# Thirteen static expert tiles and level 0's weight splits on GpSimd in a GNN and mixture-of-experts kernel

## The edit

The unrolled tiles go from 10 to 13, and a loop over single tiles inside a branch handles any further ones; the slots go from 20 to 18. The difference of W0's halves and the three w_lo subtractions of level 0 move from VectorE to GpSimd, around GpSimd's calculation of flags and ahead of its issue of the bf DMA. ScalarE zeroes two of the three blocks of a_hi at first and the third later, and writes edge_nat from lo_nat ahead of iota_lo.

```diff
-MAX_PAIRS = MAX_TILES // 2
-SLOT_TILES = 2 * (MAX_PAIRS + 2)
+SLOT_TILES = MAX_TILES + 1
-FIXED = -(-2 * NODES // P)
+FIXED = (2 * NODES + EXPERTS * P // 2) // P
...
+            pool.wait_ge(w_in[0], 32)
+            chain(pool.tensor_tensor(w_stage[:, 0, :, :], w_stage[:, 0, :, :], w_stage[:, 1, :, :], ALU.subtract))
+            pool.sem_inc(w_diffed, 1)
+            chain(w_lower(0))
+            chain(w_lower(1))
+            pool.sem_inc(w_split, 1)
             pool.wait_ge(span_read, 2)
             pool.wait_ge(max_read, 2)
...
+            chain(w_lower(2))
+            pool.sem_inc(w_split, 1)
             pool.wait_ge(xn_ready, NT)
             pool.dma_start(x_sb[:], bf.unsqueeze(0).unsqueeze(0).broadcast_to((P, NT, D)), accum_op=ALU.add)\
...
-                if AHEAD + s < FIXED + 4:
-                    gather((AHEAD + s) % (FIXED + 2), row_of[:, AHEAD + s:AHEAD + s + 1])
-
-            more = pairs(pool)
-            is_odd = odd_tile(pool)
...
+                if AHEAD + s < FIXED:
+                    gather(AHEAD + s, row_of[:, AHEAD + s:AHEAD + s + 1])
+
+            with pool.If(rest_of_tiles(pool) > 0):
+                with pool.Fori(0, rest_of_tiles(pool, 1)) as i:
+                    s = i + FIXED
+                    pool.wait_ge(y_ready, s)
+                    pool.wait_ge(scattered, s * 16)
...
-            act.activation(a_hi[:, 2:, :], ident[:, 0:1].unsqueeze(2).broadcast_to((P, NT - 2, AW)), ACT.Copy,
-                           scale=0.0).then_inc(a_zeroed, 1)
+            def zero_upper(a, b):
...
+            zero_upper(2, NT - 1)
...
+            act.wait_ge(edge_lo_done, 1)
+            act.copy(edge_nat[:, 0, :, :], lo_nat[:]).then_inc(edge_nat_done, 1)
             act.wait_ge(consts, 2)
             act.copy(iota_lo[:], count_lo[:].unsqueeze(2).broadcast_to((P, P, CT))).then_inc(tables, 1)
-            act.wait_ge(edge_lo_done, 1)
-            act.copy(edge_nat[:, 0, :, :], lo_nat[:]).then_inc(edge_nat_done, 1)
...
             key_table(1)
+            zero_upper(NT - 1, NT).then_inc(a_zeroed, 1)
...
             hot_pair(4)
-            dve.wait_ge(w_in[0], 32)
-            dve.tensor_tensor(w_stage[:, 0, :, :], w_stage[:, 0, :, :], w_stage[:, 1, :, :], ALU.subtract)\
-                .then_inc(w_diffed, 1)
             hot_pair(5)
...
-            w_lower(0)
             hot_pair(8)
-            w_lower(1).then_inc(w_split, 1)
...
-            w_lower(2).then_inc(w_split, 1)
...
-            more = pairs(pe)
-            with pe.Fori(0, more) as p:
-                for h in range(2):
-                    s = p * 2 + (FIXED + h)
-                    e_up = expert_of(pe, s + 1)
-                    e_down = expert_of(pe, s)
-                    transpose_h(s, h)
-                    up(s + 1, 1 - h, e_up)
-                    transpose_x(h, p + 1)
+            with pe.If(rest_of_tiles(pe) > 0):
+                with pe.Fori(0, rest_of_tiles(pe, 1)) as i:
```

More of the change, by code:

```diff
@@ L86 @@
 MAX_TILES = (2 * NODES + EXPERTS * (P - 1)) // P
-MAX_PAIRS = MAX_TILES // 2
-SLOT_TILES = 2 * (MAX_PAIRS + 2)
+SLOT_TILES = MAX_TILES + 1
 SPARE = NODES
-FIXED = -(-2 * NODES // P)
+FIXED = (2 * NODES + EXPERTS * P // 2) // P
 AHEAD = 5
-assert FIXED % 4 == 2 and SPARE + P <= NPAD + P
+assert AHEAD < FIXED < MAX_TILES and FIXED % 4 == 1 and SPARE + P <= NPAD + P
 def build(nc, x, src, dst, W, B, Wf, bf, Wg, bg, W1, b1, W2, b2, out):
@@ L227, in build @@
         owner_i = sb("owner_i", [1, SLOT_TILES + 1], i32, ffn)
-        pairs_i = sb("pairs_i", [1, 2], i32, ffn)
         iota_p = sb("iota_p", [P, P], f32, ffn)
@@ L231, in build @@
         x2_f = sb("x2_f", [P, NT, D], f32, ffn)
-        xg = sb("xg", [P, FIXED + 2, D], f32, ffn)
-        row_put = sb("row_put", [P, 2], i32, ffn)
-        row_get = sb("row_get", [P, 2], i32, ffn)
+        xg = sb("xg", [P, FIXED, D], f32, ffn)
+        row_get = sb("row_get", [P, 1], i32, ffn)
         xt = sb("xt", [P, KC, 2 * P], f32, ffn)
@@ L346, in build @@
         get_taken = sem("get_taken")
-        put_taken = sem("put_taken")
-        x_got = [sem(f"x_got{b}") for b in range(FIXED + 2)]
+        x_got = [sem(f"x_got{b}") for b in range(FIXED)]
         x_t_done = sem("x_t_done")
@@ L407, in gather_ps, with rest_of_tiles @@
             return (bank[0], g_ps[1])[h][:, 0:D].rearrange("p (k s) -> p k s", k=KC)
[L409 to L413, removed]
+        def rest_of_tiles(eng, least=0):
+            return eng.value_load(owner_i[0:1, SLOT_TILES:SLOT_TILES + 1], min_val=least, max_val=MAX_TILES - FIXED)
         def experts_of(kind, a, b):
@@ L521, in _ @@
             sp.dma_start(x2_rows[NPAD:, :], x2_f[:, 0, :]).then_inc(x2_stored, 16)
-            sp.wait_ge(experts_ready, 2)
-            more = pairs(sp)
-            is_odd = odd_tile(sp)
-            for h in range(2):
-                sp.wait_ge(x_got[h], more * 16 + 16)
-            sp.wait_ge(scattered, more * 32 + is_odd * 16 + FIXED * 16)
+            sp.wait_ge(experts_ready, 1)
+            rest = rest_of_tiles(sp)
+            sp.wait_ge(scattered, rest * 16 + FIXED * 16)
             sp.sem_inc(all_scattered, 1)
@@ L590, in split_weights, with w_lower @@
                 pool.sem_inc(w_split, 1)
+            def w_lower(i):
+                pool.wait_ge(w_hi_done, i + 1)
+                return pool.tensor_tensor(w_lo[:, 0, :, i * D:(i + 1) * D], w_stage[:, (1, 0, 2)[i], :, :],
+                                          w_hi[:, 0, :, i * D:(i + 1) * D].bitcast(f32), ALU.subtract)
+            pool.wait_ge(w_in[0], 32)
[4 more added lines that the diff above has]
+            pool.sem_inc(w_split, 1)
             pool.wait_ge(span_read, 2)
@@ L665, in _ @@
                 scatter(s % 4, row_of[:, s:s + 1])
-                if AHEAD + s < FIXED + 4:
-                    gather((AHEAD + s) % (FIXED + 2), row_of[:, AHEAD + s:AHEAD + s + 1])
-            more = pairs(pool)
-            is_odd = odd_tile(pool)
[L672 to L685, removed]
-                    s = p * 2 + (FIXED + h)
[L687 to L691, removed]
+                if AHEAD + s < FIXED:
[5 more added lines that the diff above has]
+                    pool.wait_ge(scattered, s * 16)
+                    pool.tensor_copy(row_get[:], row_of[:, ds(s, 1)]).then_inc(get_taken, 1)
+                    pool.wait_ge(get_taken, i + 1)
                     pool.sem_inc(pool_turn, 1)
-                    gather(h, row_get[:, h:h + 1])
-            with pool.If(is_odd > 0):
-                late_scatter(more * 2 + FIXED, 0, more * 2 + 1)
+                    gather(0, row_get[:])
+                    pool.wait_ge(y_ready, s + 1)
+                    pool.sem_inc(pool_turn, 1)
+                    scatter(0, row_get[:])
         @block.scalar
@@ L701, in _ @@
             act.activation(std[:], ident[:, 0:NT], ACT.Sqrt)
-            act.activation(a_hi[:, 2:, :], ident[:, 0:1].unsqueeze(2).broadcast_to((P, NT - 2, AW)), ACT.Copy,
-                           scale=0.0).then_inc(a_zeroed, 1)
+            def zero_upper(a, b):
+                return act.activation(a_hi[:, a:b, :], ident[:, 0:1].unsqueeze(2).broadcast_to((P, b - a, AW)), ACT.Copy,
+                                      scale=0.0)
+            zero_upper(2, NT - 1)
             def key_table(g):
@@ L930, in _ @@
                 h_transposed(s)
[L931 to L937, removed]
+                if s + 2 < FIXED:
+                    x_transposed(s + 2, s % 2)
+                if s + 1 < FIXED:
+                    gelu(s + 1, (s + 1) % 2)
+            act.wait_ge(experts_ready, 1)
+            with act.If(rest_of_tiles(act) > 0):
+                with act.Fori(0, rest_of_tiles(act, 1)) as i:
+                    s = i + FIXED
+                    x_transposed(s, 0)
+                    gelu(s, 0)
                     h_transposed(s)
[L939 to L942, removed]
         @block.vector
@@ L1314, in _ @@
             mark(dve.tensor_scalar(owner[:, 0:SLOT_TILES], owner[:, 0:SLOT_TILES], float(EXPERTS - 1), None, ALU.min))
-            mark(dve.tensor_scalar(owner[:, SLOT_TILES:], owner[:, SLOT_TILES:], 2.0, None, ALU.max))
+            mark(dve.tensor_scalar(owner[:, SLOT_TILES:], owner[:, SLOT_TILES:], 0.0, None, ALU.max))
             mark(dve.tensor_scalar(from_1[:], slot_1[:], float(P), None, ALU.subtract))
             wait_marked()
-            mark(dve.tensor_copy(owner_i[:], owner[:]))
+            dve.tensor_copy(owner_i[:], owner[:]).then_inc(experts_ready, 1)
             mark(dve.scalar_tensor_tensor(in_1[:], from_1[:], float(P), from_1[:], ALU.is_le, ALU.mult))
             wait_marked()
[L1321 to L1324, removed]
             chain(dve.tensor_tensor(place_1[:], in_1[:, 0, :], in_1[:, 1, :], ALU.max))
@@ L1336, in add_b2 @@
                 dve.tensor_tensor(y_sb[:, b, :], bank[3][:, 0:D], b2_bc[:, ds(e, 1), :], ALU.add).then_inc(y_ready, 1)
-            dve.wait_ge(experts_ready, 2)
+            dve.wait_ge(experts_ready, 1)
```

(42 more changed lines are left out.)

## The computation

```python
# 625 nodes x 256 features, 20000 edges sorted by dst, float32
x = x + gnn(layernorm(x))          # three edge convolutions, then Wf
x = x + ffn(layernorm(x))          # top 2 of 8 experts for each node

# an edge convolution
m = concat([x[dst], x[src] - x[dst]]) @ W + b
h = relu(segment_sum(m, dst) / max(cnt, 1))

# the experts
_, idx = top_k(x @ Wg + bg, 2)
mask = one_hot(idx, 8).sum(-2)
h = gelu(einsum('td,edh->teh', x, W1) + b1)     # 256 -> 512
y = einsum('teh,ehd->ted', h, W2) + b2          # 512 -> 256
out = einsum('ted,te->td', y, mask)
```

## Baseline

| | us |
|---|---|
| median of three runs (range) | 170.55 (170.27 to 170.88) |
| profiled execution, its span | 170.43, 168.5 |
| TensorE busy | 142.8 (85%) |
| VectorE busy | 89.0 (53%) |
| ScalarE busy | 66.0 (39%) |
| GpSimd busy | 67.4 (40%) |
| chain that ended last: PE, DVE, DMA, ACT | 69%, 10%, 8%, 4% |
| one hot_lo comparison on DVE (L1002), mean of 20 | 0.688 |
| one 128x512 f32 subtraction on POOL (L608) | 1.286 |

### One profiled run, no edit

How to read it: one execution, slowest core, us unless ns; L and a number is a source line. 1 busy time by engine, 2 the same in 40 slices (tenths; PEclk the granted TensorE clock), 3 DMA queues, 4 the chain that set the end, 5 groups by cost and what they waited for, 6 DMA issues and landing times.

```text
span 168.5 us, 3082 instructions
## 1 busy us (share of the span) xinstructions
PE 142.8 (85%) x990; PEld 120.3 (71%) x991; DVE 89.0 (53%) x248; ACT 66.0 (39%) x187; POOL 67.4 (40%) x86
## 2 busy tenths in 40 slices
PE   1333779999999999999999989989999999999700
PEld 1322659998999999999999867657676767657500
DVE  6699999789299951280258894322222222222110
ACT  8417894677270212140213822233344444324100
POOL 5705040000647299900002000474666666654661
PEclk9999999999999999999999999999999999999995
DMA  4969999996004997000003250132333434441332
GB/s 124 293 211 378 369 364 287 200 367 196 6 4 134 273 304 290 12 0 0 0 4 104 81 191 0 30 73 52 64 66 62 62 62 64 64 68 26 62 62 31
DMA packets 17015, 21.24 MB, mean 126 GB/s; under 512 B 1826, under 2 KB 13348, under 8 KB 16868
## 3 DMA queue, kind: packets, MB, share of 16 engines
q1 hardware_dynamic: 13796, 16.79, 30.7%
q0 software_dynamic: 3200, 4.20, 15.4%
HBM read 17.72 MB, written 3.26 MB: 125 GB/s over the span
## 4 chain that ended last, share of the span: by engine, by line
PE 69%; DVE 10%; DMA 8%; ACT 4%; issue 3%; POOLq 1%; ACTq 0%; DVEq 0%
PE cnt_ps L1726 9%; PE bank L1707 6%; PE bank L1535 5%; PE cnt_ps L1535 5%; DMA out_rows<-y_sb,row_put 4%; PE g_ps L1707 4%; PE g_ps L1398 3%; PE g_ps L1399 3%; PE g_ps L1400 3%; PE cnt_ps L1720 3%; DVE hot_lo L1002 3%; PE g_ps L1454 3%; PE bank L1454 2%; PE cnt_ps L1398 2%; PE bank L1398 2%
## 5 line engine op out<-in xcount | busy, mean ns | idle before, releaser
L1726 PE MATMUL cnt_ps<-w_sb,h_t 128*128 x104 | 24.7, 380 | 1.1 <-ACT h_t L917 1.1
L1726 PEld LDWEIGHTS cnt_ps<-w_sb,h_t 128*128 128x128 f32 x104 | 18.8, 190 | 3.8 <-issue 1.8
L654 POOL DMA_INDIRECT out_rows<-y_sb,row_of x10 | 15.9, 1594 | 12.5 <-DMA out_rows<-y_sb,row_of 9.8
L648 POOL DMA_INDIRECT xg<-x_rows,row_of x12 | 11.9, 992 | 18.6 <-DVE row_of L1367 15.3
L1336 DVE TENSOR_TENSOR y_sb<-cnt_ps,b_bc 128x256 f32<-128x256 f32 x13 | 5.5, 425 | 17.9 <-PE cnt_ps L1726 16.6
L1002 DVE TENSOR_TENSOR hot_lo<-iota_lo,edge_rel 125x1024 bf16<-125x1024 int16 x20 | 13.8, 688 | 1.1 <-PE g_ps L1454 1.1
L1707 PE MATMUL bank<-w_sb,xt 128*128 x28 | 13.4, 600 | 0.7 <-ACT xt L921 0.5
L1454 PE MATMUL bank<-hot_key,hot_lo 125*128 125x45 bf16 (+4 forms) x80 | 8.4, 245 | 5.5 <-DVE hot_key L1005 4.1
L1332 DVE TENSOR_TENSOR h_pre<-bank,b_bc 128x512 f32<-128x512 f32 x7 | 4.8, 692 | 13.5 <-PE bank L1707 13.5
L917 ACT COPY h_t<-cnt_ps 128x512 f32<-128x512 f32 x13 | 7.6, 586 | 10.4 <-PE cnt_ps L1720 10.4
L913 ACT ACTIVATE h_act<-h_pre 128x512 f32<-128x512 f32 x13 | 8.2, 630 | 9.0 <-DVE h_pre L1332 9.0
(11 more groups left out here) (290 smaller groups left out, 408.0 us busy)
## 6 DMA issues: line engine op xcount, KB each, us to landing
w_sb<-in_L_ffn_W SPq DMA_DIRECT2D x16, 512.0 KB, 9.4
b_bc<-in_L_ffn_b SPq DMA_DIRECT2D x8, 256.0 KB, 5.0
w_stage<-in_L_gnn_W SPq DMA_DIRECT2D x3, 512.0 KB, 5.0
w_stage<-in_L_gnn_Wf SPq DMA_DIRECT2D x4, 256.0 KB, 5.6
b_bc<-in_L_ffn_b SPq DMA_DIRECT2D x1, 1024.0 KB, 9.5
x_sb<-in_L_gnn_bf POOLq DMA_DIRECT2D x1, 640.0 KB, 14.2
x_rows<-x_f SPq DMA_DIRECT2D x1, 640.0 KB, 3.3
x_sb<-in_x SPq DMA_DIRECT2D x1, 512.0 KB
```

The source lines that it names most:

```text
L648: pool.indirect_dma_start(out=xg[:, b, :], out_offset=None, in_=x2_rows, in_offset=bass.IndirectOffsetOnAxis(ap=rows, axis=0)).then_inc(x_ ...
L654: pool.indirect_dma_start(out=out, out_offset=bass.IndirectOffsetOnAxis(ap=rows, axis=0), in_=y_sb[:, b, :], in_offset=None, compute_op=AL ...
L1726: last = pe.matmul(bank[3][:, 0:D], h_t[:, k, :], w2_sb[:, ds(e, 1), k, :], start=k == 0, stop=k == HC - 1)
```

## Measured

The edit saved 0.92% of the run time.

| | before | after |
|---|---|---|
| median of 13 runs (range), us | 170.23 (169.51 to 170.88) | 168.77 (167.86 to 169.80) |
| ratio, 95% interval | | 0.9908 (0.9887 to 0.9929) |
| profiled execution, its span, us | 170.43, 168.5 | 169.40, 167.2 |
| TensorE, VectorE busy, us | 142.8, 89.0 | 142.9, 89.4 |
| GpSimd busy, us | 67.4 | 69.6 |

The kernel is faster by 0.9%, some 1.6 us. VectorE is no less busy, although four rows left it.

A forecast was written before the change was run, and what follows sets the result against it. The chain was taken to run through ScalarE's setup and VectorE's one-hot pairs at the start and successive scatters at the end: 170.55 - 0.9 - 0.9 - 0.1 = 168.65 us, predicted as 168.7, range 167.2 to 170.4 us.

The forecast's parts named there:

- the start: First part of the chain, ScalarE's setup then VectorE's one-hot pairs: 0.6 + 0.7 - 0.4 = 0.9 us gained.
- the routing: Routing with 18 slots, together with the dropped spare transpose: 0.1 us gained.
- the end: Last three scatters, each waiting for the one before: unrolled at 4.10 us instead of 4.66; 1.7 us possible, 0.9 counted.
- the 0.75 us that it read behind it: Looped tiles at the end: time from a scatter's landing to the next issue; if it stays, little is gained.
- Its first term: ScalarE's setup: edge_nat ahead of iota_lo, ready before VectorE's half, so the transposes start 0.6 us earlier.
- The 0.7 us for the difference of W0's halves: VectorE's part of the starting chain: the weight difference stands there with 0.74 us and goes; 0.7 us gained.
- forecast at 0.4 us for two of them: VectorE's part of the starting chain: two GpSimd subtractions of some 1.29 us each run beside it; 0.4 us lost.
- the stretch from 18 to 25 us: Chain said to run through TensorE and ScalarE there, so nothing counted for the three w_lo subtractions leaving VectorE.
- The strongest way to the other side: VectorE stops during two GpSimd subtractions, 2.6 us lost instead of 0.4; scatters keep pace: 171.75 us; slower had chance 0.10.

## Afterwards

### Why the prediction was right, and which steps missed

The forecast of 168.7 us met the measured 168.77 by luck, as a sum of terms that missed on both sides: the start brought 0.9 us less than forecast, the routing 0.6 less, and the end 0.8 more. Besides, the forecast counted from 170.55 us, the median of three runs, where 13 runs gave 170.23; it had a gain of 1.9 us, and between the medians 1.5 were measured. The main cause of the gain is the unrolling of the last three expert tiles, which takes GpSimd's loop from between the scatters: with the tiles changed alone the kernel took 168.95 us against 170.05, ratio 0.9925 (0.9892 to 0.9958), and with all of the start changed alone 170.21 against 169.98, ratio 1.0003 (0.9972 to 1.0034).

- **The end, forecast 0.9 us, was undersized.** From the tenth scatter to the last, the five traces of kernels with the loop take 13.71 to 14.05 us and the three of kernels with 13 unrolled tiles 12.06 to 12.29, some 1.7 us less. The forecast named this as the most that unrolling could bring and took about half, in case the landing and the 0.75 us that it read behind it stayed. The landing did stay, at 3.8 us; the time from it to the next issue, 0.80 us by the chain of waits, fell to about 0.27. With the loop kept and only its gathers left out, the three steps took 13.98 us and the kernel 170.27 against 170.05, ratio 0.9997 (0.9969 to 1.0025), so the gathers are not what the loop costs. The chain of waits of the kernel after still runs through TensorE for most of the tiles, 1.72 + 0.22 + 1.73 + 0.44 = 4.11 us each, as much as a step of the scatters; only at the end is the landing alone late, as the last y_sb is ready at 160.03 us and its scatter starts at 162.05.
- **The routing, forecast 0.1 us gained, went the other way.** Eighteen slots made a few VectorE rows shorter (row_in_tile 0.37 us in place of 0.40), but TensorE now reads 11 experts' numbers, not 9, ahead of its first transpose of h, and stood there for 0.55 us, 0.08 before. With the reads moved behind the second up product the gap moved with them, and the kernel took 168.14 us against 169.98, ratio 0.9893 (0.9871 to 0.9916). The forecast didn't look at what the longer unrolled part must read beforehand. About 1.7 - 0.5 = 1.2 us are left, beside 0.0075 x 170.05 = 1.3 us measured for the tiles.
- **The start, forecast 0.9 us, brought nothing that can be measured.** Its first term was right where it acts: with edge_nat written ahead of iota_lo the first one-hot comparison began 0.6 us earlier, 5.84 us in place of 6.44. The 0.7 us for the difference of W0's halves were taken back by the overlap with GpSimd's subtractions, forecast at 0.4 us for two of them in VectorE's part of the chain. That price was taken from a comparison that was 0.1 us longer beside a small GpSimd row. The difference itself ran beside the batch statistics and cost VectorE nothing (1.72 us for their five rows, 1.73 before). Beside each of the three w_lo subtractions, though, one VectorE row ended only behind it: these held rows took 1.57, 1.50 and 1.74 us in place of 0.68, 0.42 and 0.68, together 3.0 us more. The forecast left the stretch from 18 to 25 us out, as the chain ran there through TensorE and ScalarE; the last subtraction put VectorE into it, and in the kernel after the chain stands there for 1.17 us from 24.39 us on. With the four subtractions moved alone, TensorE was 0.47 us ahead at its first transposes of x (18.32 us against 18.79) and 0.01 ahead after the last held row (27.22 against 27.23); the kernel took 170.46 us against 170.05, ratio 1.0008 (0.9983 to 1.0034).
- **What became of the 0.6 us.** In the trace of the kernel after 0.5 us of it are left behind the last held row (TensorE's next product begins at 26.70 us against 27.23) and when the level 0 sums begin (41.78 against 42.27), and 0.2 at the sums of level 1 (62.97 against 63.17). That last stretch took 20.90 to 21.99 us in eight traces, with no order by what was changed, and ahead of it TensorE goes over from 0.21 us for a 128x256 matmul to 0.12 earlier in some traces than in others, which moves the level 0 sums by up to 0.7 us. So a lead of this size can't be followed through one trace to the end. ScalarE's order changed alone was slower, 171.01 us against 170.05, ratio 1.0058 (1.0027 to 1.0088), although the one execution that was profiled kept its lead; this stays open.
- **The strongest way to the other side** had VectorE stop while GpSimd subtracts, 2.6 us in the chain, with the scatters at their old pace. The first half happens in part: a held row ends only behind the subtraction, but with the subtractions moved alone TensorE lost 0.46 us of its lead up to the end of the last one, not 2.6. The second half didn't come: in the kernel after the last three steps of the scatters took 12.28 us in place of 13.97. The first subtraction took 2.28 us in place of 1.27. VectorE had comparisons in a row until 16.32 us, so it seems to have begun its work only then; that is a reading of the rows, and no run tests it.

On the held rows the Trainium skill, SBUF — State Buffer, section "Who interferes with whom", says that a VectorE instruction with two SBUF inputs contends with a GpSimd instruction that reads SBUF, and that the one that comes first keeps the shared ports until it is done. The traces agree: the comparison that began at 16.43 us ended at 18.00, 0.55 us behind GpSimd's subtraction (15.17 + 2.28 = 17.45), a little less than the 0.68 us that it takes alone, and the other two ended 0.28 and 0.55 us behind theirs. The same section says that an instruction with one SBUF input, outside the modes that use both ports, doesn't contend; the batch statistics beside the difference, 1.72 against 1.73 us, agree.

### What to carry to other kernels

In a chain of DMAs that wait for each other, subtract the landing from the step: what is left is the issuing engine's own path, and the loop with registers had 0.80 us there, straight code 0.27. Before work goes from VectorE to GpSimd, look at the VectorE rows that will run beside it: comparisons that read two tiles in SBUF were held for 3.0 us by three subtractions, batch statistics that read one weren't held at all. Look also at whether a held row can put VectorE into a stretch of the chain where it wasn't. Unrolling has a price where the registers are read; put it in the sum. Reads can be moved to where the engine waits anyway, though the move tried here brought no gain that could be measured.

### What the runs showed that I had not expected

Taking the loop's two gathers away, about 1.03 us of GpSimd each, left the three steps of the scatters at 13.98 us against 13.97: they ran while a scatter landed, and ended about as it did (157.84 us against 157.81, 162.36 against 162.42). A move of single instructions on one engine gave a ratio of 1.0058 in the timing while its profiled execution, the fastest of 12, showed every early stage ahead; with executions from 169.95 to 172.41 us a single trace is not the median. TensorE's step for the same 128x256 matmuls fell from 0.21 to 0.12 us at about 28 us in one trace and beyond 30.5 in another, and at different times in two kernels with the same start.
